# Attention of three chunks moved beside the first spline jobs of a KAN block

## What was changed

The first normalization, attention and second normalization of chunk 0 are done by themselves, and spline job 0 follows at once. The jobs then come as first layer of chunk 0, two second-layer tiles of it, first layer of chunk 1, the two other second-layer tiles of chunk 0, and then as before. Steps of the attention and second normalization of chunks 1 to 3 lie between the groups of jobs 0 to 6 (and 7 on VectorE). The normalization centres by one product with a matrix and VectorE keeps a copy of the result; columns are spread over rows by four small products with a broadcast operand in place of a diagonal made by GpSimd and one product. Batch norm and relu of attention's output move from ScalarE to VectorE. In the first six jobs the fourth group is clamped by VectorE like the others, where ScalarE made a ramp. Job 1's clamps no longer lie among job 0's last cubes and splines, which now directly follow job 0. The diff, cut (blank lines and buffer placement are left out):

```diff
+FIRST_RAMP = 6
...
         def hidden_tile(c):
-            return 0 if isinstance(c, int) and c == 0 else (MT + 1) * (c - 1) + 1
+            if isinstance(c, int) and c < 2:
+                return (0, 3)[c]
+            return (MT + 1) * (c - 1) + 1
+        FIRST_OUTPUTS = (1, 2, 4, 5)
+        def ramped(n):
+            return not isinstance(n, int) or n >= FIRST_RAMP
+        def clamps_before(n):
+            return (NG - 1) * n + FIRST_RAMP if ramped(n) else NG * n
+        def distances(n, g):
+            return first_da[:, g % 2] if isinstance(n, int) and n == 0 else da[:, g % 2]
...
         def ln_centre(eng, j, c, src):
-            eng.wait_ge(s_ln[j]["mean_ps"], c + 1)
-            nc.vector.tensor_tensor(chunk(xc, c), chunk(src, c), ps[:, LN_BANKS[j][c][0], :], ALU.subtract)\
-                .then_inc(s_ln[j]["centred"], 1)
+            nc.tensor.matmul(ln_bank(j, c, 0), centre_w[:, :], chunk(src, c), start=True, stop=True)\
+                .then_inc(s_ln[j]["centred_ps"], 1)
+        def ln_keep(eng, j, c):
+            eng.wait_ge(s_ln[j]["squared"], c + 1)
+            nc.vector.tensor_copy(chunk(xn, c), ln_bank(j, c, 0)).then_inc(s_ln[j]["kept"], 1)
...
+        def on_rows(out, columns):
+            for m in range(CH // P):
+                ins = nc.tensor.matmul(out[:, m * P:(m + 1) * P], columns[:, m:m + 1].to_broadcast([P, P]), ident,
+                                       start=True, stop=True)
+            return ins
+        def ln_bcast(eng, j, c):
             eng.wait_ge(s_ln[j]["inv"], c + 1)
-            nc.gpsimd.tensor_tensor(chunk(sq, c).rearrange("p (b n) -> p b n", n=P),
-                                    ident.unsqueeze(1).to_broadcast([P, CH // P, P]),
-                                    devs(c).unsqueeze(2).to_broadcast([P, CH // P, P]), ALU.mult).then_inc(s_ln[j]["diag"], 1)
-        def ln_bcast(eng, j, c):
-            eng.wait_ge(s_ln[j]["diag"], c + 1)
-            nc.tensor.matmul(ps[:, LN_BANKS[j][c][3], :], ones[:, :], chunk(sq, c), start=True, stop=True)\
-                .then_inc(s_ln[j]["bcast_ps"], 1)
+            on_rows(ln_bank(j, c, 1), devs(c)).then_inc(s_ln[j]["bcast_ps"], 1)
         def ln_scale(eng, j, c):
+            eng.wait_ge(s_ln[j]["kept"], c + 1)
             eng.wait_ge(s_ln[j]["bcast_ps"], c + 1)
-            nc.vector.tensor_tensor(chunk(xn, c), chunk(xc, c), ps[:, LN_BANKS[j][c][3], :], ALU.mult)\
+            nc.vector.tensor_tensor(chunk(xn, c), chunk(xn, c), ln_bank(j, c, 1), ALU.mult)\
                 .then_inc(s_ln[j]["done"], 1)
...
+            def exp_table():
+                nc.scalar.activation(touch[:, 0:1], eps[:, :], ACT.Exp)
+            def sqrt_table():
+                nc.scalar.activation(touch[:, 1:2], eps[:, :], ACT.Sqrt)
+            def deviation(c):
+                sqrt_table()
+                ln_sd(act, 1, c)
...
+            ln_square(act, 0, 0)
+            ln_square(act, 0, 1)
+            ln_sd(act, 0, 0)
+            ln_square(act, 0, 2)
             qk_out(0)
-            ln_sd(act, 0, NC - 1)
-            nc.scalar.activation(touch[:, 0:1], eps[:, :], ACT.Exp)
+            ln_sd(act, 0, 1)
+            exp_table()
+            exps(0)
             output_out(0)
-            qk_out(1)
-            output_out(1)
-            exps(0)
-            exps(1)
-            relu_out(0)
-            relu_out(1)
-            qk_out(2)
-            output_out(2)
+            ln_square(act, 0, 3)
+            sqrt_table()
+            ln_sd(act, 0, 2)
+            ln_sd(act, 0, 3)
             ln_square(act, 1, 0)
...
             ln_square(act, 1, 0)
...
+            ln_sd(act, 1, 0)
+            BESIDE = {0: {1: (lambda: qk_out(1),)},
+                      1: {0: (lambda: output_out(1),)},
+                      2: {0: (lambda: ln_square(act, 1, 1),), 1: (lambda: exps(2),), 2: (lambda: deviation(1),)},
+                      3: {0: (lambda: output_out(2), lambda: first_copy(2)), 1: (lambda: query_out(3, 0),),
+                          2: (lambda: first_copy(3),), 3: (lambda: query_out(3, 1), lambda: ln_square(act, 1, 2))},
+                      4: {1: (lambda: deviation(2), lambda: exps_of(3, 0)), 3: (lambda: exps_of(3, 1),)},
+                      5: {1: (lambda: output_out(3),)},
+                      6: {1: (lambda: ln_square(act, 1, 3),), 3: (lambda: deviation(3),)}}
+            def first_copy(m):
+                if m < MT - 1:
+                    act.wait_ge(s_h0ps, m + 1)
+                else:
+                    act.wait_ge(s_used, NG + 1)
+                nc.scalar.activation(hidden_features(m), ps[:, m, :], ACT.Copy).then_inc(s_h3, 1)
+            def after_first():
+                qk_out(2)
+                exp_table()
+                exps(1)
...
                 act.wait_ge(s_ln[1]["done"], 1)
+                if job is general_job:
+                    act.wait_ge(s_zx, NC)
+                job(0, chunk(xn, 0), BESIDE[0])
+                after_first()
+                first_copy(0)
                 act.wait_ge(s_zx, NC)
-                job(0, chunk(xn, 0), beside_first)
+                act.wait_ge(s_h3, 1)
+                job(FIRST_OUTPUTS[0], hidden_features(0), BESIDE[1])
+                first_copy(1)
+                act.wait_ge(s_h3, 2)
+                job(FIRST_OUTPUTS[1], hidden_features(1), BESIDE[2])
                 act.wait_ge(s_ln[1]["done"], 2)
-                job(hidden_tile(1), chunk(xn, 1))
-                first_h_jobs()
-                act.wait_ge(s_ln[1]["done"], NC)
-                with act.Fori(2, NC) as c:
-                    job(hidden_tile(c), chunk(xn, c))
+                job(hidden_tile(1), chunk(xn, 1), BESIDE[3])
+                for m in (2, 3):
+                    act.wait_ge(s_h3, m + 1)
+                    job(FIRST_OUTPUTS[m], hidden_features(m), BESIDE[2 + m])
+                for c in range(2, NC):
+                    act.wait_ge(s_ln[1]["done"], c + 1)
+                    job(hidden_tile(c), chunk(xn, c), BESIDE.get(hidden_tile(c), {}))
                     h_out(c - 1)
                     h_jobs(c - 1, output_tile(c - 1))
...
+            def beside_first(m):
+                if m == 0:
+                    values(1)
+                    key_sums(1)
+                elif m == 1:
+                    key_scales(1)
+                    scores1(2)
+                    centre2(1)
+                elif m == 2:
+                    ln_var(pe, 1, 1)
+                    values(2)
+                    key_sums(2)
+                    ln_bcast(pe, 1, 1)
+                else:
+                    key_scales(2)
+                    pe.wait_ge(s_ln[1]["done"], 2)
+                    query(3, 0)
+            def beside_outputs(m):
+                if m == 0:
+                    pe.wait_ge(s_q1, 7)
+                    query(3, 1)
+                    centre2(2)
+                elif m == 1:
+                    ln_var(pe, 1, 2)
+                    scores_of(3, 0)
+                elif m == 2:
+                    ln_var(pe, 1, 3)
+                else:
+                    ln_bcast(pe, 1, 3)
+            def beside_second(k):
+                if k == 1:
+                    pe.wait_ge(s_e, 2 * BC * 3 + 2)
+                    scores_of(3, 1)
+                elif k == 2:
+                    ln_bcast(pe, 1, 2)
+                elif k == 3:
+                    values(3)
+                elif k == 5:
+                    key_sums(3)
+                elif k == 7:
+                    key_scales(3)
+                elif k == 8:
+                    centre2(3)
...
+            def first_output(m):
+                n = FIRST_OUTPUTS[m]
+                for k in range(SLOTS):
+                    operands_ready(n, k)
+                    ins = nc.tensor.matmul(out_bank(0), w2[:, m, k, :], operand(n, k),
+                                           start=(m == 0 and k == 0), stop=(m == MT - 1 and k == SLOTS - 1))
+                    if k % GB == 0:
+                        ins.then_inc(s_used, 1)
+                beside_outputs(m)
             first_hidden()
+            first_output(0)
+            first_output(1)
             hidden(1, hidden_tile(1))
-            output(0, output_tile(0))
+            first_output(2)
+            first_output(3)
...
             def scaled_output(c):
                 dve.wait_ge(s_bps, c + 1)
                 dve.wait_ge(s_v1, c + 1)
-                if c >= 2:
-                    dve.wait_ge(s_yr, c - 1)
-                nc.vector.tensor_tensor(sv[c % 2], v1[c % 2], ps[:, sets(c, 1), :], ALU.mult).then_inc(s_sv, 1)
+                nc.vector.tensor_tensor(v1[c], v1[c], l1_bank(c, 0), ALU.mult).then_inc(s_sv, 1)
+                dve.wait_ge(s_sv, c + 1)
+                nc.vector.tensor_scalar(v1[c], v1[c], bn[:, 2:3], bn[:, 3:4], ALU.mult, ALU.add).then_inc(s_yr, 1)
             def result(c):
                 dve.wait_ge(s_zx, c + 1)
                 dve.wait_ge(s_yr, c + 1)
```

(208 more changed lines are left out.)

300 lines of the change are left out of this document (105 added, 195 removed).

## The program it belongs to

```
x = x + channel_attention(group_norm(x))        # convolutions, 8 heads, softmax of 16 x 16 scores
t = tokens of x                                  # [8, 256, 128]
z = layer_norm(t)
att = softmax((z Wq + bq) (z Wk + bk)^T)         # 256 x 256 for each image
col = sum of att over the queries
y = ((col / (1e-9 + col)) * (z Wv + bv)) Wo + bo
t = t + relu(batch_norm(y)) + z
u = layer_norm(t)
h = silu(u) W1b + splines(u) W1s                 # 128 -> 512, 8 cubic B-splines for each feature
t = t + silu(h) W2b + splines(h) W2s             # 512 -> 128
```

## The kernel as it stood

| | before |
|---|---|
| median time | 498.01 us |
| profiled execution | 497.68 us, span 495.9 us |
| VectorE (DVE) busy | 435.3 us, 88% |
| TensorE (PE) busy | 406.0 us, 82% |
| ScalarE (ACT) busy | 374.1 us, 75% |
| GpSimd (POOL) busy | 36.1 us, 7% |

### Its profile

The page is one execution under the profiler, slowest core; times in us unless marked ns, Lnnn a source line. Parts: engine busy times, 40 slices in busy tenths (PEclk is TensorE's granted clock), DMA queues, the critical chain, the costliest instruction groups (busy, mean ns, idle before and its releaser), DMA issues.

```text
span 495.9 us, 4020 instructions
## 1 busy us (share of the span) xinstructions
PE 406.0 (82%) x1036; PEld 188.7 (38%) x1036; DVE 435.3 (88%) x548; ACT 374.1 (75%) x535; POOL 36.1 (7%) x46
## 2 busy tenths in 40 slices
PE   3999978497995699799999999955999945565574
PEld 2334544365581444344444444421444411221221
DVE  4999979653336899999999999999999999999996
ACT  1572355436357989998899989988998899989980
POOL 9100013022311200000000000000000000000000
PEclk9999999799788599999999999998899999988979
DMA  8500000000000000000000000000000000000000
GB/s 314 227 0 2 0 0 0 2 0 1 0 0 1 1 0 1 0 0 1 0 1 0 0 1 0 0 0 21 0 0 0 0 0 22 1 0 21 0 1 22
DMA packets 3200, 7.93 MB, mean 16 GB/s; under 512 B 368, under 2 KB 2672, under 8 KB 2928
## 3 DMA queue, kind: packets, MB, share of 16 engines
q1 hardware_dynamic: 2608, 7.08, 3.7%
q10 hardware_dynamic: 576, 0.66, 0.5%
HBM read 6.69 MB, written 1.05 MB: 16 GB/s over the span
## 4 chain that ended last, share of the span: by engine, by line
PE 47%; DVE 36%; ACT 7%; issue 6%; DVEq 2%; DMA 1%; SPq 0%; ACTq 0%
PE ps L957 13%; PE ps L985 12%; DVE arena L1268 10%; DVE arena L1266 10%; DVE arena L1283 6%; PE ps L754 5%; PE ps L736 3%; DVE arena L1285 3%; PE ps L865 2%; PE ps L884 2%; ACT x L613 2%; DVE arena L1260 2%; PE ps L765 2%; DMA x<-in_x 1%; PE ps L317 1%
## 5 line engine op out<-in xcount | busy, mean ns | idle before, releaser
L985 PE MATMUL ps<-arena,w 128*128 128x512 f32 (+1 forms) x288 | 138.3, 628 | 46.9 <-DVE arena L1283 35.3
L985 PEld LDWEIGHTS ps<-arena,w 128*128 128x128 f32 x288 | 54.4, 197 | 130.3 <-issue 91.3
L1268 DVE SCALAR_TENSOR_TENSOR arena<-arena,kn 128x1024 f32<-128x1024 f32 x80 | 103.2, 1290 | 0.0
L586 ACT ACTIVATE arena<-arena 128x1024 f32<-128x1024 f32 x80 | 83.9, 1049 | 25.4 <-DVE arena L1260 23.5
L957 PE MATMUL ps<-arena,w 128*128 (+1 forms) x216 | 96.8, 610 | 5.7 <-ACT arena L656 3.2
L1266 DVE TENSOR_TENSOR arena<-arena 128x1024 f32<-128x1024 f32 x80 | 97.6, 1220 | 0.0
L587 ACT ACTIVATE arena<-arena,kn 128x1024 f32<-128x1024 f32 x80 | 90.7, 1133 | 0.0
L613 ACT ACTIVATE x<-arena,neg_knots 128x512 f32 (+1 forms) x128 | 84.4, 707 | 0.0
L1283 DVE SCALAR_TENSOR_TENSOR arena<-arena 128x1024 f32 (+1 forms) x60 | 73.3, 1222 | 3.2 <-DVE arena L1268 2.9
L957 PEld LDWEIGHTS ps<-arena,w 128*128 128x128 f32 x216 | 42.0, 195 | 60.2 <-issue 56.2
L1260 DVE TENSOR_SCALAR arena<-x,kn 128x1024 f32<-128x1024 f32 x60 | 48.6, 809 | 2.2 <-ACT x L613 2.2
(11 more groups left out here) (169 smaller groups left out, 367.2 us busy)
## 6 DMA issues: line engine op xcount, KB each, us to landing
w<-in_w SPq DMA_DIRECT2D x2, 2304.0 KB, 13.4
x<-in_x SPq DMA_DIRECT2D x4, 256.0 KB, 5.5
out<-t SPq DMA_DIRECT2D x4, 256.0 KB, 2.2
arena<-in_wa ACTq DMA_DIRECT2D x1, 288.0 KB, 5.4
arena<-in_wb SPq DMA_DIRECT2D x1, 256.0 KB, 6.3
consts<-in_consts ACTq DMA_DIRECT2D x1, 192.0 KB, 4.0
arena<-in_consts ACTq DMA_DIRECT2D x1, 136.0 KB, 6.6
vecs<-in_vecs ACTq DMA_DIRECT2D x1, 28.0 KB, 5.7
```

Of the source, the lines that this page charges most:

```text
L586: nc.scalar.activation(outer[:, g], neg[:, g], ACT.Square).then_inc(s_uv, 1)
L985: ins = nc.tensor.matmul(out_bank(c), w2[:, m, k, :], operand(n0 + m, k), start=(m == 0 and k == 0), stop=(m == MT - 1 and k == SLOTS - 1))
L1268: nc.vector.scalar_tensor_tensor(inner[:, g], neg[:, g], kn[:, 0:1], inner[:, g], ALU.add if g < NG - 1 else ALU.subtract, ALU.mult)\
```

## A guess before measuring

It took VectorE to bound the spline jobs: 495.9 us of span, minus 27 for the early start, plus 15 of work and 9 of net idle, gives 493, about 495 as time; 8 times in 10 between 484 and 505.

## Measured

Slower: a run takes 1.5% more time than it did.

The changed kernel takes 505.82 us (median of 4 runs, 503.37 to 506.06) against 497.85 us before: a ratio of 1.0151, 95% interval 1.0125 to 1.0177. The prediction was 495 us. The profiled execution took 506.06 us with a span of 504.2 us, 8.3 us more than before.

What follows compares the result with a forecast made beforehand.

Steps and rivals of the forecast that it cites:

- the work that moves: VectorE's attention work of chunks 1 to 3 (9 us), second passes over scaled outputs (1.5), six clamps (4.9): together +15.
- the early start: Before job 0: with chunk 0 alone through, the first distance comes at about 124 us instead of 150.85, -27.
- five steps: Chunk 0's chain: two normalizations about 7 us each, projections, scores and exponentials about 7, key sums 2.5, scaling and result about 4.
- net new idle time: VectorE waiting in the spline jobs: about 6 us in job 1, 6 in jobs 2 to 6, some 3 gone; net +9.
- changes of tables and small waits in jobs 2 to 6: Jobs 2 to 6 change tables and wait for small steps across engines: about +6 us of VectorE idle time.
- The idle time that was forecast between job 0 and job 1: Job 1 needs features from job 0's last splines, so a row of steps precedes its first cube: about +6 us.
- The way named for the other side: Table loads and attention passes make ScalarE later beside jobs 1 to 6, 2 to 3 us more each: about 505 us.

## Review

### Why the prediction was wrong

**The outcome and its main cause.** VectorE bounds the spline jobs. The change lets it begin 21.4 us earlier and then takes 29.95 us more in jobs 0 to 10: 13.7 us are instructions, 16.2 us are additional idle time. The forecast was 3 us of span won and the result is 8.3 us lost. Of the some 11 us between them 7.2 are idle time beyond the forecast and 5.6 an early start that came out smaller; the instructions were 1.3 us below the forecast, and the end of the kernel 0.3 us shorter. The main cause is the idle time, and most of it comes from what stands in ScalarE's queue ahead of the operands that VectorE wants next. Three small edits on ScalarE's side (a silu instruction of one column before the loop, which also leaves 11 of the 18 table loads; the last square root one job later; a pair of squares ahead of a wait) keep the arithmetic as it is. Together they cut the idle time of these jobs from 20.75 to 13.69 us and the jobs from 215.05 to 207.50 us, and brought the kernel from 505.82 us, 1.0151 of the time before, to 498.50 us, 1.0025 of it (1.0005 to 1.0045).

**Right: the work that moves.** The prediction had VectorE's attention work behind the start (9 us), a second pass over the scaled output (1.5) and six clamps (4.9), together +15. Measured are 9.6 us of attention, normalization and additions and 4.7 us of clamps, less 0.6 on the cubes: +13.7. That part came as forecast, so it is not what the forecast missed. Taking some of it back brings little: with the six ramps back on ScalarE 4.4 us of clamps went, 2.6 us of idle time came, and the kernel took 503.98 us.

**Mis-sized: the early start, forecast as 27 us.** It is 21.4 us; the first distance comes at 129.47 us and not at 124. The prediction walked the chain of chunk 0 with durations of the kernel before. Three of its five steps came about as forecast: the first normalization took 7.3 us (forecast 7), projections to exponentials 6.6 (7), key sums 2.8 (2.5). The second normalization took 9.7 us and not 7, scaling and result 4.9 and not 4, and the stage began 0.9 us later; the other 0.7 us are rounding, as the steps of the forecast end at 124.7. The largest miss, the second normalization, is the end of the chain (start, us, what):

```profile
100.99 0.86 PE ps L302 x2
101.85 0.79 PE ps L325 x8
...
119.74 2.08 PE ps L302 x2
121.81 1.71 PE ps L342 x8
123.52 1.50 PE ps L325 x8
125.02 3.64 PE ps L342 x16
```

One product with the centring matrix takes 0.86 us at 101 and 2.08 us at 120. The granted clock was 1.00 from 101 to 113 us, 0.84 from 113 to 117 and 0.50, that is 1.2 of 2.4 GHz, from 117 to 129. Three stretches of the changed kernel, then one of the kernel without square root tables, in which the second normalization of chunks 1 to 3 takes squares for square roots (the granted clock is the third number from the end):

```profile
113.00:117.00 4.00, 4.00 (x32) 4.00 (x31) 1.10 (x4) 2.81 (x5) 0.14 (x1) 0.84 0.00 0
117.00:121.00 4.00, 3.33 (x13) 2.73 (x13) 2.08 (x5) 0.27 (x1) 0.00 (x0) 0.50 0.01 4
121.00:125.00 4.00, 4.00 (x18) 3.48 (x17) 1.38 (x2) 0.60 (x1) 0.61 (x1) 0.50 0.00 0
...
121.00:125.00 4.00, 4.00 (x26) 3.41 (x25) 1.56 (x3) 0.86 (x2) 0.68 (x1) 0.76 0.02 4
```

The last four rows of the chain take 8.93 us. With the durations at full clock (0.86 and 0.79 above, 0.90 for a spreading and 1.91 for two, from the chains of this kernel and of the one without square root tables) they would take 4.46. So the slow clock cost 4.5 us here, by this estimate, more than the whole miss of 2.7 us in this step. The same rows hold a second thing that the walk left out: the spreading products of chunks 2 and 3 (the row of 1.71 us and half of the last) lie in TensorE's queue between the steps of chunk 0. No run moved them. The kernel without square root tables has the same instructions up to here; it got the full clock back inside 121 to 125 us and made its first clamp at 128.33 us instead of 130.84, though its chain had begun 0.3 us later.

The Trainium skill, "TensorE: Matmul & The Clock Gate", section "What's actually happening", names these two clocks and has the lower one behind idleness. The levels agree with the trace. The idleness does not: the clock fell between 113 and 117 us, and from 97 to 117 us the profile shows TensorE busy for 19.87 of 20 us, much of it on chains of small products. The measurement decides: in this stretch the busy share did not announce the fall.

**Wrong: net new idle time of 9 us.** It is 16.2. The prediction allowed a net 3 us in jobs 0 and 1 (6 new, 3 gone), about 6 us for changes of tables and small waits in jobs 2 to 6, and nothing behind them. Measured are 4.3, 10.2 and 1.8 us more than before. Three places were missed or mis-sized.

- A loop that starts with another table, for which the prediction had nothing. The loop over four second-layer jobs is entered behind a square root and repeated behind a silu, and in it the trace has two loads in every pass, 1.28 us each, at the first squares and at the silu. Jobs 7 to 9 took 17.25 instead of 16.37 us. With the silu instruction ahead of the loop there are none in it, jobs 8 and 9 took 16.35 us, and the kernel took 502.32 us.
- The end of job 6, 5.3 us. ScalarE has there a table load, the last deviation, four copies (2.05 us together) and a second load, and then the squares for which VectorE waits; a third load stands ahead of the next distances. The tables were the visible part: with square roots made squares and no load left, 3.85 us of the gap stayed, since ScalarE then stood 2.43 us for TensorE's sums. With the silu instruction in place and the deviation in job 7 the gap was 0.92 us instead of 4.14; job 7, where two loads went with it, then had 1.20 us, and the kernel took 499.37 us.
- The way from job 2 to job 3, 3.6 us. ScalarE waited 3.98 us for chunk 1's normalization with squares behind the wait that did not need it (a row of its timeline: start, us, instruction, idle time before it). With one pair moved ahead the idle time was 0.44 us instead of 3.74; of the difference 0.87 us were a wait for TensorE, which ran at a faster clock in that execution (0.83 against 0.66 from 180 to 190 us).

```profile
190.62 1.06 ACT L596 ACTIVATE arena<-arena 128x1024 f32<-128x1024 f32 x1 [3.98 <-DVE xn L354]
```

The idle time that was forecast between job 0 and job 1, about 6 us, came: 1.41 and 4.01 us in front of the reciprocal and of the next clamp, plus 0.51. It remains in every kernel tried but the one with no change of table behind the first silu (squares in place of square roots and exponentials for chunks 1 to 3; 498.45 us), where the 4.01 us were 2.73: a table load of 1.28 us less.

**The way named for the other side** gave about 505 us, from ScalarE being late beside jobs 1 to 6 by 2 to 3 us each. The measured time is near it, in part by luck. Jobs 3 and 5 had no idle time, jobs 2 and 6 most of it, and jobs 7 to 9 were not named; the idle time beyond the forecast was 7.2 us, where 2 to 3 us for each of six jobs make 12 to 18, and 5.6 us came from the early start, which this way left at its forecast.

On the size of a load: the Trainium skill, "ScalarE: Activation LUTs", section "What ACT_TABLE_LOAD costs", has 1283 ns for the load, which the trace confirms with 1.28 us, and about 2.66 us with a drain. The drain does not show here: the load at 265.03 us is followed by an activation at 266.33. The section "Table sets: the hidden batching unit" asks to group functions by table; the changed kernel spreads square roots and exponentials over jobs 0 to 6 and pays 5.4 us of VectorE's time for its changes of table (20.75 us of idle time against 15.38 with a single load left behind the first distance).

**What stays open.** After the three changes of order 13.7 us of idle time remain against 4.5 before, 7.6 of them in jobs 0 and 1 and 3.2 in job 4, where VectorE waits for scores; the change is then still 0.25% slower. The wait in job 4 is one for TensorE, which is busy for all of 200 to 220 us at a granted clock of 1.00: it was 1.46 us in the changed kernel and 2.85 to 3.18 us in four of the six kernels made from it, one of which (silu instruction, last square root one job later) changes nothing ahead of job 4. So part of what is won ahead of it can be lost there again. Nothing was tried on the clock in front of job 0, so its 4.5 us are an estimate from the traces and were not shown by a run. And no run took the 9.6 us of attention and normalization work off VectorE, so what they cost beyond their own time is not known.

### What to carry to other kernels

When side work is put between the steps of a stage that another engine bounds, count for each in-order queue not only its busy time but what stands behind each wait: with its three table loads gone job 6 kept 3.85 of 5.33 us of idle time, behind a wait of 2.43 us. Look at the table that a loop is entered with and the one it ends with; if they differ, put one tiny activation in front of the loop. And walk a chain of small dependent steps with the durations of the slow clock as the pessimistic case: here 2.08 us for a product that takes 0.86 us at full clock.

### What the runs showed of the hardware that was not expected

- A table mismatch at the entry of this loop cost two loads in each pass, not one at its start: 8 loads of 1.28 us in four passes, and none once the table was in place beforehand.
- The granted TensorE clock fell to 0.50 by 117 us, behind 20 us of which TensorE was busy for 19.87, and its return differed between executions of the same instructions in this stretch: in the 121 to 125 us slice 0.50 in the changed kernel, 0.76 in the one without square root tables. Ten runs of the kernel with all three changes of order lie between 496.83 us at a mean clock of 0.941 and 501.76 us at 0.925.
- Taking table loads out of a queue may gain less than their duration: without the square root tables job 6 lost 1.5 of its 5.3 us of idle time, although three loads (3.8 us) had gone.
